# First attention with two heads per projection, and an earlier copy in the rotary projections

**Trace summary.** How to read it: one execution, slowest core, us unless ns; L and a number is a source line. 1 busy time by engine, 2 the same in 40 slices (tenths; PEclk the granted TensorE clock), 3 DMA queues, 4 the chain that set the end, 5 groups by cost and what they waited for, 6 DMA issues and landing times. The chain is left out here.

```text
span 2744.8 us, 46182 instructions
## 1 busy us (share of the span) xinstructions
PE 2361.9 (86%) x15767; PEld 1587.3 (58%) x15845; DVE 1940.9 (71%) x3658; ACT 1581.5 (58%) x2855; POOL 925.2 (34%) x1003
## 2 busy tenths in 40 slices
PE   2899999999999587699999666699999579999998
PEld 1676676776677355333333233355555458888886
DVE  6877877877877488688888456577776356666664
ACT  3777777777777143377777411176666245454443
POOL 3544445454544111111111111113333334444453
PEclk8999999999999899699999878799999679999999
DMA  4000000000000477433333012322221335454542
GB/s 102 16 1 16 17 1 16 16 1 9 1 1 1 127 245 237 142 94 100 115 94 96 22 48 71 100 73 75 67 75 38 93 126 155 146 147 139 151 141 56
DMA packets 178455, 217.83 MB, mean 79 GB/s; under 512 B 45343, under 2 KB 123424, under 8 KB 178240
## 3 DMA queue, kind: packets, MB, share of 16 engines
q1 hardware_dynamic: 162560, 181.16, 21.6%
q0 software_dynamic: 15680, 33.88, 5.1%
HBM read 156.16 MB, written 64.55 MB: 80 GB/s over the span
## 5 line engine op out<-in xcount | busy, mean ns | idle before, releaser
L349 POOL TENSOR_SCALAR l_row_probs<-l_row_probs,l_sums_inv 128x384 f32<-128x384 f32 (+2 forms) x384 | 374.1, 990 | 462.6 <-DVE l_sums_inv L476 462.6
L1090 DVE TENSOR_REDUCE l_maxes<-l_ps 128x2 fp32r<-128x1024 f32 x256 | 311.3, 1222 | 64.7 <-PE l_ps L968 61.1
L1143 ACT ACTIVATE l_probs<-l_ps 128x1024 f32<-128x1024 f32 x256 | 258.1, 1022 | 91.8 <-PE l_ps L1007 91.4
L565 ACT ACTIVATE l_row_probs<-l_ps,l_minus_max 128x512 f32<-128x512 f32 (+3 forms) x512 | 262.2, 530 | 0.9 <-DVE l_minus_max L459 0.9
L1090 DVE TENSOR_REDUCE sa_maxes<-sa_ps 128x2 fp32r<-128x1024 f32 (+3 forms) x256 | 204.0, 820 | 80.8 <-PE sa_ps L976 80.8
L700 PE MATMUL l_ps<-l_K,l_Q 128*128 128x256 f32 (+2 forms) x1024 | 253.2, 367 | 0.1
L459 DVE TENSOR_REDUCE l_minus_max<-l_ps 128x1 f32<-128x512 f32 (+3 forms) x512 | 213.3, 473 | 0.2 <-PE l_ps L702 0.2
L1143 ACT ACTIVATE sa_probs<-sa_ps 128x1024 f32<-128x1024 f32 (+1 forms) x192 | 165.8, 878 | 82.7 <-PE sa_ps L1016 82.7
L700 PEld LDWEIGHTS l_ps<-l_K,l_Q 128*128 128x128 f32 x1024 | 164.4, 190 | 24.8 <-issue 0.3
L716 PE MATMUL l_ps<-ident,l_row_probs 128*128 128x128 f32 x1280 | 164.3, 275 | 1.7 <-POOL l_row_probs L349 1.4
L2552 ACT ACTIVATE X<-ex_ps 128x512 f32<-128x512 f32 x114 | 68.3, 599 | 165.3 <-PE ex_ps L2494 165.3
(11 more groups left out here) (367 smaller groups left out, 5795.7 us busy)
## 6 DMA issues: line engine op xcount, KB each, us to landing
ex_raw<-in_L_ffn_w_dram SPq DMA_DIRECT2D x171, 256.0 KB, 3.6
l_QS<-l_q SPq DMA_DIRECT2D x192, 64.0 KB, 2.2
l_KS<-l_k SPq DMA_DIRECT2D x192, 64.0 KB, 2.2
sa_QS<-sa_q SPq DMA_DIRECT2D x192, 64.0 KB, 2.2
l_v<-kv_V SPq DMA_DIRECT2D x8, 1024.0 KB, 6.8
l_V<-l_v SPq DMA_DIRECT2D x32, 256.0 KB, 2.6
sa_KS<-sa_k SPq DMA_DIRECT2D x192, 32.0 KB, 1.8
X<-in_x_dram SPq DMA_DIRECT2D x8, 512.0 KB, 5.2
```

Of the source, the lines that this page charges most:

```text
L349: pool.tensor_scalar(part, part, sums_inv[:, n % 2, qt:qt + 1], None, ALU.mult).then_inc(scaled, 1)
L565: act.activation(row_probs[:, n % 2, to:to + w], ps[:, at:at + w], ACT.Exp, bias=minus_max[:, n % 2, qt:qt + 1], accum_out=sums[:, n % 2, ...
L1090: dve.tensor_reduce(self.maxes[:, n % 3, slot:slot + HALF + 1:HALF], ps[:, to:to + 2 * BANK].rearrange("p (e m) -> p e m", e=2)[:, :, off: ...
L1143: act.activation(self.probs[:, n % 4, :, to:to + w], ps[:, at:at + 2 * BANK].rearrange("p (e m) -> p e m", e=2)[:, :, 0:w], ACT.Exp, scale ...
```

**Old kernel.**

| what | value |
|---|---|
| time, median of 3 runs | 2742.26 us (2741.52 to 2743.34) |
| the profiled execution: its time, its span | 2746.45 us, 2744.8 us |
| TensorE, VectorE, ScalarE busy, share of the span | 86%, 71%, 58% |
| TensorE, VectorE, ScalarE busy from 400 to 600 us (200 us of the first attention) | 185.86, 158.82, 151.68 us |
| granted clock from 400 to 600 us, DMA share | 1.00, 0.04 |
| TensorE, VectorE, ScalarE busy from 1650 to 1670 us (20 us of the rotary projections) | 15.23, 12.53, 3.29 us |
| granted clock from 1650 to 1670 us | 0.83 |

**Computes.**

```python
# first attention (x normalised, ctx as keys and values)
q = jnp.einsum('bpm,hmd->bphd', fp8_round(query_input), fp8_round(W_Q)) + b_Q
k = jnp.einsum('bpm,hmd->bphd', fp8_round(key_input), fp8_round(W_K)) + b_K
v = jnp.einsum('bpm,hmd->bphd', fp8_round(value_input), fp8_round(W_V)) + b_V
scores = jnp.einsum('bqhd,bkhd->bhqk', q, k) / jnp.float32(np.sqrt(D))
scores = jnp.where(causal[None, None], scores, jnp.float32(IGNORE))
pattern = jax.nn.softmax(scores, axis=-1)
z = jnp.einsum('bkhd,bhqk->bqhd', v, pattern)
out = jnp.einsum('bqhd,hdm->bqm', z, W_O) + b_O
...
# projections of the self-attention (16 query heads, 4 key heads of 16)
q = q * cos + _rotate_half(q) * sin
k = k * cos + _rotate_half(k) * sin
```

**Modification.** In the first attention one projection now makes two heads, on the two halves of the partitions, with weights that hold each head once: Q of a pair in even steps, K of the pair in the odd step behind it, one step further ahead (LEAD 4). ScalarE writes the high parts of the pair, VectorE the low parts, and eight DMAs of 128 KB per pair (64 partitions of 2 KB) copy them within SBUF to the places where the scores read them: Q1 has the high part on partitions 0 to 63 and the low part on 64 to 127, K1 the high part on both. The product of the queries' high part with the keys' low part is taken from the pair's high part as it stands, against a K2 whose other half is zero. VectorE's part for K moves from ahead of the maxima to behind the reciprocals. The doubling of the weights at the start is gone. In the rotary projections ScalarE's copy of the turned rows of the next sequence moves ahead of the copy that makes the high part of the queries.

```diff
-    LEAD = 3
+    LEAD = 4
...
-        wq = sb("wq", [P, DC, H, 2, DH0], BF16)
-        wk = sb("wk", [P, DC, H, 2, DH0], BF16)
-        wv = sb("wv", [P, DC, H * DH0], BF16)
+        wq, wk, wv = (sb(n, [P, DC, H * DH0], BF16) for n in ("wq", "wk", "wv"))
         wo = sb("wo", [P, NPAIR, D])
-        bq, bk, bv = sb("bq", [P, H]), sb("bk", [P, H]), sb("bv", [P, NPAIR])
+        bq, bk, bv = (sb(n, [P, NPAIR]) for n in ("bq", "bk", "bv"))
...
+        Q_hi, Q_lo, K_hi = (sb(n, [P, 2, S], F32R) for n in ("Q_hi", "Q_lo", "K_hi"))
...
-        stages = sb("stage", [P, WN])[:, :], probs[:, :, :].rearrange("p s n -> p (s n)")[:, 0:WN]
+        stages = V[:, 1, :, :].rearrange("p t n -> p (t n)")[:, 0:WN], probs[:, :, :].rearrange("p s n -> p (s n)")[:, 0:WN]
...
+        def queries_in(n):
+
+            return (n + LEAD) // 2 if (n + LEAD) % 2 == 0 and n + LEAD < N else None
+
+        def keys_in(n):
+
+            return queries_in(n - 1) if n > -LEAD else None
+
+        def half_of(m):
+
+            return slice(m % 2 * DH0, (m % 2 + 1) * DH0)
...
+            def spread(to, rows, pair, src, signal):
+
+                for m in (2 * pair, 2 * pair + 1):
+                    sp.dma_start(to[rows, m % SLOTS, :].bitcast(F32), src[half_of(m), pair % 2, :].bitcast(F32)
+                                 ).then_inc(signal[pair % 2], 16)
+
+            load_ctx(1)
+            for n, i, h in steps(-LEAD):
+                pair = queries_in(n)
+                if pair is not None:
+                    sp.wait_ge(q_hi, pair + 1)
+                    if pair >= 2:
+                        sp.wait_ge(rows_psum, ALL_SETS * (2 * pair - 2))
+                    spread(Q1, slice(0, DH0), pair, Q_hi, q_put)
+                    sp.wait_ge(q_lo, pair + 1)
+                    spread(Q1, slice(DH0, P), pair, Q_lo, q_put)
+                pair = keys_in(n)
+                if pair is not None:
+                    sp.wait_ge(k_hi, pair + 1)
+                    spread(K1, slice(0, DH0), pair, K_hi, k_put)
+                    spread(K1, slice(DH0, P), pair, K_hi, k_put)
+                if n >= 0 and h == 8 and i + 2 < B:
+                    load_ctx(i + 2)
+            for r in range(2):
+                sp.wait_ge(q_put[r], 64 * (N // 4))
+                sp.wait_ge(k_put[r], 64 * (N // 4))
...
-            def q_part(m):
-
-                dve.wait_ge(q_hi, m + 1)
-                lo = Q1[DH0:P, m % SLOTS, :]
-                dve.scalar_tensor_tensor(out=lo, in0=ps[DH0:P, MISC:MISC + S], scalar=bq[DH0:P, m % H:m % H + 1],
-                                         in1=lo.bitcast(F32), op0=ALU.add, op1=ALU.subtract).then_inc(q_lo, 1)
-
-            def k_part(m):
-                dve.wait_ge(k_hi, m + 1)
-                if m >= SLOTS:
-                    dve.wait_ge(rows_psum, ALL_SETS * (m - SLOTS + 1))
-                dve.scalar_tensor_tensor(out=K2[0:DH0, m % SLOTS, :], in0=ps[0:DH0, MISC:MISC + S],
-                                         scalar=bk[0:DH0, m % H:m % H + 1], in1=K1[0:DH0, m % SLOTS, :].bitcast(F32),
-                                         op0=ALU.add, op1=ALU.subtract).then_inc(k_lo, 1)
+            def q_part(pair):
+
+                dve.wait_ge(q_hi, pair + 1)
+                if pair >= 2:
+                    dve.wait_ge(q_put[pair % 2], 64 * (pair // 2))
+                dve.scalar_tensor_tensor(out=Q_lo[:, pair % 2, :], in0=ps[:, MISC:MISC + S],
+                                         scalar=bq[:, pair % NPAIR:pair % NPAIR + 1],
+                                         in1=Q_hi[:, pair % 2, :].bitcast(F32), op0=ALU.add, op1=ALU.subtract
+                                         ).then_inc(q_lo, 1)
+
+            def k_part(pair):
+                dve.wait_ge(k_hi, pair + 1)
+                if pair >= 2:
+                    dve.wait_ge(rows_psum, ALL_SETS * (2 * pair - 2))
+                for m in (2 * pair, 2 * pair + 1):
+                    half = half_of(m)
+                    dve.scalar_tensor_tensor(out=K2[half, m % SLOTS, :], in0=ps[half, MISC:MISC + S],
+                                             scalar=bk[half, pair % NPAIR:pair % NPAIR + 1],
+                                             in1=K_hi[half, pair % 2, :].bitcast(F32), op0=ALU.add, op1=ALU.subtract
+                                             ).then_inc(k_lo, 1)
 
...
             for n, i, h in steps(-LEAD):
                 if is_head(n - 1):
                     take_turned(n - 1)
-                if is_head(n + LEAD - 1) and n > -LEAD:
-                    k_part(n + LEAD - 1)
                 if is_head(n + 1):
                     row_max(n + 1)
-                if is_head(n + LEAD):
-                    q_part(n + LEAD)
+                if queries_in(n) is not None:
+                    q_part(queries_in(n))
                 if is_head(n + 1):
                     invert_sums(n + 1, 0)
                     scale_last(n + 1)
                     invert_sums(n + 1, 1)
                     invert_sums(n + 1, 2)
+                if keys_in(n) is not None:
+                    k_part(keys_in(n))
...
-            def q_part(m):
-                act.wait_ge(q_psum, m + 1)
-                if m >= SLOTS:
-                    act.wait_ge(rows_psum, ALL_SETS * (m - SLOTS + 1))
-                act.activation(Q1[:, m % SLOTS, :], ps[:, MISC:MISC + S], ACT.Identity, bias=bq[:, m % H:m % H + 1]
-                               ).then_inc(q_hi, 1)
-
-            def k_part(m):
-                act.wait_ge(k_psum, m + 1)
-                if m >= SLOTS:
-                    act.wait_ge(k_lo, m - SLOTS + 1)
-                act.activation(K1[:, m % SLOTS, :], ps[:, MISC:MISC + S], ACT.Identity, bias=bk[:, m % H:m % H + 1]
-                               ).then_inc(k_hi, 1)
+            def q_part(pair):
+                act.wait_ge(q_psum, pair + 1)
+                if pair >= 2:
+                    act.wait_ge(rows_psum, ALL_SETS * (2 * pair - 2))
+                    act.wait_ge(q_put[pair % 2], 64 * (pair // 2))
+                act.activation(Q_hi[:, pair % 2, :], ps[:, MISC:MISC + S], ACT.Identity,
+                               bias=bq[:, pair % NPAIR:pair % NPAIR + 1]).then_inc(q_hi, 1)
+
+            def k_part(pair):
+                act.wait_ge(k_psum, pair + 1)
+                if pair >= 2:
+                    act.wait_ge(k_lo, 2 * (pair - 1))
+                    act.wait_ge(k_put[pair % 2], 64 * (pair // 2))
+                act.activation(K_hi[:, pair % 2, :], ps[:, MISC:MISC + S], ACT.Identity,
+                               bias=bk[:, pair % NPAIR:pair % NPAIR + 1]).then_inc(k_hi, 1)
 
...
-            def double(n):
-                act.wait_ge(wts_ready, n + 1)
-                w = (wq, wk)[n - 1]
-                act.activation(w[:, :, :, 1, :].rearrange("p c h d -> p (c h) d"),
-                               w[:, :, :, 0, :].rearrange("p c h d -> p (c h) d"), ACT.Copy).then_inc(doubled, 1)
...
-            double(1)
-            double(2)
             act.wait_ge(wts_ld, 16 * 8)
             act.wait_ge(tables_ready, 3)
             act.preload_act_table_set("natural_log_exp_and_others")
             for n, i, h in steps(-LEAD):
-                if is_head(n + LEAD - 1) and n > -LEAD:
-                    k_part(n + LEAD - 1)
+                if keys_in(n) is not None:
+                    k_part(keys_in(n))
                 if is_head(n - 1):
                     take_turned(n - 1)
-                if is_head(n + LEAD):
-                    q_part(n + LEAD)
+                if queries_in(n) is not None:
+                    q_part(queries_in(n))
...
-            def project_q(m):
-                if m % H == 0:
-                    pe.wait_ge(xnT_ready, m // H + 1)
-                if m:
-
-                    pe.wait_ge(k_hi, m)
-                    pe.wait_ge(k_lo, m)
+            def project_q(pair):
+                if pair % NPAIR == 0:
+                    pe.wait_ge(xnT_ready, pair // NPAIR + 1)
+                if pair:
+
+                    pe.wait_ge(k_hi, pair)
+                    pe.wait_ge(k_lo, 2 * pair)
+                at = pair % NPAIR * P
                 for c in range(DC):
-                    mm = pe.matmul(ps[:, MISC:MISC + S], wq[:, c, m % H, :, :].rearrange("p e d -> p (e d)"),
-                                   xnT[:, m // H % 2, c, :], start=(c == 0), stop=(c == DC - 1))
+                    mm = pe.matmul(ps[:, MISC:MISC + S], wq[:, c, at:at + P], xnT[:, pair // NPAIR % 2, c, :],
+                                   start=(c == 0), stop=(c == DC - 1))
                 mm.then_inc(q_psum, 1)
 
-            def project_k(m):
-                if m % H == 0:
-                    pe.wait_ge(ctxT_ready, m // H + 1)
-
-                pe.wait_ge(q_lo, m + 1)
+            def project_k(pair):
+                if pair % NPAIR == 0:
+                    pe.wait_ge(ctxT_ready, pair // NPAIR + 1)
+                if pair == 0:
+                    pe.wait_ge(wts_ready, 3)
+
```

(50 more changed lines are left out.)

**Forecast.** TensorE was taken to bound the first attention, with VectorE and ScalarE mostly waiting for it. The sum was 2742 - 77 - 1 - 20 = 2644 us; the forecast was 2646 us, 8 times in 10 between 2618 and 2684 us.

**After the run.** Run time went down by 3.5%.

The kernel after takes 2645.74 us (median of 4 runs, 2642.91 to 2647.20), before 2742.80 us on the same chip: a ratio of 0.9645, 95% interval 0.9629 to 0.9662, or 97 us less. The profiled execution spans 2642.8 us (before 2744.8 us).

What follows compares the result with a forecast made beforehand.

Steps and rivals of the forecast that it cites:

- 77 us for the first attention: First attention: fewer projection matmuls on TensorE save 55 us and less TensorE idling 20 to 25, together about 77 us.
- 1 us for its start: Start of the first attention: the doubling of weights goes, but VectorE's weight work still sets the first scores; about 1 us.
- 20 us for the rotary projections: Rotary projections: ScalarE's copy for the next sequence starts about 3 us earlier; 21 us over seven sequences, 20 in the sum.
- Half of the projections' busy time, I count 55.: First attention, Q and K projections on TensorE: half the busy time is 71 us, some overlapping fill, so 55 us saved.
- Half of the idle time is 27 us, I count 20 to 25.: First attention: TensorE's idle time ahead of Q and K projections halves, 27 us, of which 20 to 25 us is counted.
- VectorE's part of K ends a whole step before the bank is wanted.: First attention: VectorE's part of K finishes a step early and no longer precedes the maxima, supporting 20 to 25 us saved.
- the strongest way to be slower: First attention: queued transfers land after scores want them, 2.5 us in each of 64 pairs, about 2805 us; any slowdown over 0.2%: 0.05.
- The step that ScalarE's copy starts about 3 us earlier: Rotary projections: the next sequence's copy starts earlier, removing waits of TensorE (4.71 us) and VectorE (3.50 us); 21 us over seven sequences.
- The milder rival: First attention: a new limit in the loop of scores, maxima and exponentials leaves half the gain; no separate chance given.

**Why the prediction was right, and where its parts were not.**

The prediction was 2646 us and the measured time 2645.74 us. The sum had 77 us for the first attention, 1 us for its start and 20 us for the rotary projections, and the traces show 77.3, 1.7 and 24. That the time was met within 0.3 us is luck: these three make 103 us, where the medians are 97 us apart, and a repetition of the kernel after took 2640.28 us. And the 77 us were made up of causes that don't divide as it said.

**The main cause.** TensorE bounds the first attention, and a step of it had two kinds of cost in its projections of Q and K: the matmuls themselves, and the waits for one shared PSUM bank that ScalarE and VectorE must have read. The change halves the number of both, and about half of the gain hangs on each. Four kernels show it: before; before with half of the projection matmuls; after with every projection made twice; after. A fifth has the first attention of after, with only the rotary copy put back. TensorE in each, in this order, from the mask matmul of the first block of scores to that of the last (length, busy us and instructions, granted clock, DMA share, GB/s):

```profile
61.60:887.30 825.70, 764.83 (x4917) 1.00 0.03 8
```

```profile
60.30:856.50 796.20, 725.98 (x4743) 0.99 0.03 8
```

```profile
63.10:852.10 789.00, 759.10 (x4987) 1.00 0.40 88
```

```profile
59.90:808.30 748.40, 705.66 (x4671) 0.99 0.43 93
```

```profile
60.10:811.60 751.50, 715.56 (x4739) 0.99 0.42 93
```

The traces of before and of after miss 78 and 68 matmul records of the projections there, by the starts of their neighbours each the first of a group, and the time until the second shows as idle. The last two columns have them put back, which is an estimate for these two kernels; for the first attention of after the fifth trace, which misses none, has 35.9 us idle and 715.6 us busy.

| kernel | stage us | TensorE idle, as recorded | idle us | busy us |
|---|---|---|---|---|
| before | 825.5 | 60.9 | 52 | 774 |
| before, half of the projection matmuls | 796.0 | 70.2 | 70 | 726 |
| after, every projection made twice | 788.8 | 29.9 | 30 | 759 |
| after | 748.2 | 42.7 | 35 | 714 |

Halving the matmuls alone took 29.5 us off; everything else that is new, with as many matmuls as before, took 36.7 us off. The two add to 66.2; the other 11 us come only when both are there. The same first attention took 744.4, 748.2 and 751.3 us in three traces, so each of these differences is uncertain by some 4 us. What is new beside the matmuls is a bundle: half as many hand-overs, one step more of lead, one VectorE pass and two ScalarE copies fewer per pair, transfers that place the parts, and the place of VectorE's part of K. Only the last was tried alone: put back ahead of the maxima, the stage took 759.5 us, 8 to 15 us more. Transfers made twice over cost nothing that shows, as said below. What the rest is worth singly stays open.

**"Half of the projections' busy time, I count 55."** As an account of before against after this holds roughly: busy time fell by 60 us. As the price of the matmuls it was too high for this loop. Four matmuls of 512 columns fewer in each of 64 pairs are 54 us at 0.21 us each (two in a row took 0.59 us, one 0.38). Taken from the kernel before, they brought 29.5 us, since busy time shrank by 48 us and idle time grew by 18. Put back into the kernel after, they cost 40.6 us: busy time grew by 45, and idle time shrank by 5. The other 12 us of busy time came with the pairing, in which there are half as many groups. A projection that starts behind a wait shows 0.38 us for its first matmul, 0.17 more than a following one adds, and 128 groups fewer are at most 22 us of that. That this is the cause is worked out from these durations; no run isolated it. The Trainium skill, page "TensorE: Matmul & The Clock Gate", section "Wait — 56ns, not 53.3ns?", has 215.7 ns from start to start for 512 columns at the full clock; the 0.21 us of this trace agree with it.

**"Half of the idle time is 27 us, I count 20 to 25."** Idle time fell by 17 us, a little less than that. The rows that were halved come from the trace with missing records (156 and 161 matmuls of Q and K for 178 and 180 weight loads), which made busy time too small and idle time too large; in the sum the two errors work against each other. As a cause the new order is worth more than its idle time in the account: with the number of matmuls unchanged 22 us of idle time went (52 to 30 us) and 15 us of busy time.

**"VectorE's part of K ends a whole step before the bank is wanted."** This step failed. VectorE gets to it only behind the maxima and the reciprocals, at the end of the odd step, and where that step is short it ends after TensorE is through with the next scores: in 25 pairs between 200 and 800 us TensorE waited for it, up to 0.6 us each, 14.8 us in all, in the trace without missing records (18.9 us in that of after). The timeline of the kernel after shows one of them (start, duration, instruction):

```profile
298.25 1.53 DVE L527 SCALAR_TENSOR_TENSOR l_K<-l_ps,l_bk,l_K_hi 64x512 fp32r<-64x512 f32 x2
...
299.10 0.22 PE L742 MATMUL l_ps<-mask_qk,identr 128*128 128x128 f32 x1
...
299.92 0.59 PE L705 MATMUL l_ps<-l_xnT,l_wq 128*128 128x512 bf16 x2 [0.60 <-DVE l_K L527]
```

TensorE is done with the scores at 299.32 us, VectorE with K at 299.78 us, and only then can Q be projected into the bank. Moving that part ahead of the maxima removed this wait and made another, 21.2 us of scores waiting for exponentials, with a stage 8 to 15 us longer in the traces.

**The transfers.** The prediction held that eight DMAs of 128 KB per pair would land in about 3 us with 12 us to spare, and named their lateness as the strongest way to be slower, at about 2805 us. They landed in 2.3 us. With every transfer made twice the DMA share rose from 0.43 to 0.84, TensorE stayed as busy (569.9 of 600 us in both traces), and the time moved from 2640.28 to 2646.06 us, of which the trace places 4.5 us at the start, where the first scores have no lead over the first keys. The Trainium skill, page "DMA: Bandwidth & Descriptors", section "Anatomy of one DMA — SWDGE (gpsimd) path", puts nearly all of a small transfer's time into a fixed part of about 2.0 us. The landing times of this case, 2.2 us for 64 KB and 2.3 us for 128 KB, fit that, though they went over another queue than the one that the page measured.

**The rotary projections.** The step that ScalarE's copy starts about 3 us earlier in each of seven sequences, and that TensorE's 4.71 us and VectorE's 3.50 us of waiting shrink by as much, held: the distance from one sequence to the next fell from 20.6 to 17.1 us. With the copy alone moved in the kernel before, it took 2723.58 us beside 2745.96 us. The estimate of 20 us was slightly small: seven times 3.5 us are 24, as in the trace. VectorE's whole wait for K, 3.50 us, went in most sequences, not just part of it.

**The milder rival,** a new limit in the loop of scores, maxima and exponentials that leaves half of the gain, didn't come: from 200 to 800 us the kernel after shows no wait of scores for exponentials. It comes as soon as VectorE does 1.5 us of other work ahead of the maxima (21.2 us in those 600).

**What to carry to other kernels.**

Where the bounding engine also waits at every hand-over of a shared buffer, work and waits don't add: removing matmuls alone lengthened the waits and returned 30 of 54 us, while half as many groups, each as full as before, took both down. A sum from busy and idle rows can come out right while its causes are wrong, and such rows are themselves off where matmul records are missing: compare their number with the weight loads; one run with the old amount of work in the new order, and one with less work in the old order, show what each is worth. In a loop in fixed order, look where the buffer's last reader stands in its own engine's program, not only how many steps lie between.

**What was not expected of the hardware.**

Between 200 and 800 us, VectorE's maxima went from 473 ns on average before to 485 ns after, and ScalarE's exponentials from 530 to 539 ns. With twice the transfers (DMA share 0.84) they stayed at 484 and 538 ns, so this doesn't grow with the traffic. With the same transfers but VectorE's part of K ahead of the maxima, the exponentials took 527 ns and the maxima 482 ns: the longer exponentials go with the order of the work, not with the transfers. What made the maxima longer stays open. Copies of 128 KB within SBUF, eight per pair, landed in 2.3 us each in the kernel after and in 2.3 to 2.4 us with sixteen per pair, and TensorE was busy 569.9 of 600 us in both.
